# The inner rows of an expert tile, transposed by 32x32 blocks on VectorE and sixteen DMAs inside SBUF

### What does this kernel compute?

```python
x = x + attn(layernorm(x))           # per token, no sequence mixing
# _L0_ffn_ref, on layernorm(x): D = 256, F = 512, E = 8, TOP_K = 2
logits_BSE = jnp.einsum('BSD,DE->BSE', x, router_kernel_DE)
probs_BSE = jax.nn.softmax(logits_BSE.astype(jnp.float32), axis=-1)
weights_BSK, indices_BSK = jax.lax.top_k(probs_BSE, TOP_K)
norm_weights_BSK = jax.nn.softmax(weights_BSK, axis=-1)
...
gating_BSEF = jnp.einsum('BSD,EDF->BSEF', x, kernel_gating_EDF)
act_BSEF = jax.nn.silu(gating_BSEF)
up_BSEF = jnp.einsum('BSD,EDF->BSEF', x, kernel_up_EDF)
fuse_BSEF = act_BSEF * up_BSEF
down_BSED = jnp.einsum('BSEF,EFD->BSED', fuse_BSEF, kernel_down_EFD)
out_BSD = jnp.einsum('BSED,BSE->BSD', down_BSED, full_weights_BSE)
```

### What was edited?

VectorE transposes h within its 32x32 blocks into a new tile, h_blocks. SyncE then issues sixteen DMAs for each tile, each of which takes 32 partitions by 128 columns of h_blocks to other partitions of h_moved, in runs of 32 float32 (128 bytes), so that all blocks stand transposed. ScalarE and VectorE now make the high and the low part from h_moved in SBUF instead of from PSUM, two slots after h was made instead of one, with the order of the inner values permuted; the down weights are permuted on the host to match. The four TensorE transposes are gone. h_blocks is single and h_moved double; VectorE waits for the moves of tile k-1 before it writes h_blocks for tile k. A further line sets the scratch size of the software DMA queue.

```diff
...
 TILES = TOP_K * TOKENS // P + E - 1
 DUMMY = E * REGION
 DUMP = TOKENS
+B = 32
+Q = P // B

 EARLY = 6
 LOOP_FROM, LOOP_TO = 3, GROUPS - 1
...
     at[0] = moe_at
     xg_t = place("xg_t", [P, 2, 2, DC, P], f32r)
     h = place("h", [P, F], f32)
+    h_blocks = place("h_blocks", [P, F], f32)
+    h_moved = place("h_moved", [P, 2, Q, FC, B], f32)
     ht = place("ht", [P, 2, FC, P], f32r)
     y = place("y", [P, 2, D], f32)
     xg = place("xg", [P, 2, ROW], f32)
...
         w_lo = sem("w_lo")
         act_own = sem("act_own")
         dve_own = sem("dve_own")
-        passed = {nc.gpsimd: sem("pool_passed"), nc.vector: sem("dve_passed")}
+        passed = {nc.gpsimd: sem("pool_passed"), nc.vector: sem("dve_passed"), nc.sync: sem("sp_passed")}
         pad_row = sem("pad_row")
         ended = sem("ended")
         padded = sem("padded")
...
         up_done = sem("up_done")
         act_done = sem("act_done")
         h_done = sem("h_done")
-        th_done = sem("th_done")
+        blocks_done = sem("blocks_done")
+        moved = [sem(f"moved{i}") for i in range(2)]
         hh_done = sem("hh_done")
         hl_done = sem("hl_done")
         down_done = sem("down_done")
...
             q = u % 4 - n
             return 2 * (j + (q // 4)) + q % 4 // 2 + 1

-        xbank, hbank, ybank = psum[4], psum[5], psum[6]
+        xbank, ybank = psum[4], psum[6]
+
+        def moved_count(u, j, n):
+
+            q = u % 4 - n
+            return 2 * (j + (q // 4)) + q % 4 // 2 + 1
+
+        def chunks_of(part):
+
+            return ht[:, part].rearrange("p c (i s) -> p i c s", s=B)
         gates = [(z[:, 0], z[:, 1]), (z[:, 2], z[:, 3])]

         with nc.Block() as block:
...
             @block.sync
             def _(eng):
                 def slot(k, u, j):
-                    if u >= 2:
-
-                        eng.wait_ge(tx_done, k - 1)
-                        eng.wait_ge(ids_kept, k - 1)
-                    row = eng.value_load(table[0:1, 1, bass.ds(k, 1)], min_val=0, max_val=DUMMY)
-                    eng.dma_start(xg[:, u % 2], sorted_rows[bass.ds(row, P), :]).then_inc(load_row[u % 2], 16)
-
-                run_tiles(eng, slot, 0)
+                    if u < TILES:
+                        if u >= 2:
+
+                            eng.wait_ge(tx_done, k - 1)
+                            eng.wait_ge(ids_kept, k - 1)
+                        row = eng.value_load(table[0:1, 1, bass.ds(k, 1)], min_val=0, max_val=DUMMY)
+                        eng.dma_start(xg[:, u % 2], sorted_rows[bass.ds(row, P), :]).then_inc(load_row[u % 2], 16)
+                    if u >= 3:
+                        b = (u - 3) % 2
+                        if u >= 5:
+                            wait_apart(eng, hl_done, k - 4)
+                        wait_apart(eng, blocks_done, k - 2)
+                        for i in range(Q):
+                            for a in range(Q):
+                                eng.dma_start(h_moved[a * B:(a + 1) * B, b, i],
+                                              h_blocks[i * B:(i + 1) * B, a * P:(a + 1) * P]
+                                              .rearrange("p (c s) -> p c s", s=B)).then_inc(moved[b], 16)
+
+                run_tiles(eng, slot, 3)

             @block.gpsimd
             def _(eng):
...
                 def slot(k, u, j):
                     if u + 1 < TILES:
                         high_x(k + 1, u + 1)
+                    if u >= 2:
+                        b = u % 2
+                        eng.wait_ge(moved[b], 16 * Q * Q * moved_count(u, j, 2))
+                        need(eng, down_done, k - 2)
+                        A.activation(chunks_of(0), h_moved[:, b], ACT.Copy).then_inc(hh_done, 1)
                     if u < TILES:
                         eng.wait_ge(gate_done, k + 1)
-                        need(eng, th_done, k)
+                        need(eng, blocks_done, k)
                         A.activation(h[:], gates[u % 2][0], ACT.Silu).then_inc(act_done, 1)
-                    if 1 <= u <= TILES:
-                        eng.wait_ge(th_done, k)
-                        need(eng, down_done, k - 1)
-                        A.activation(ht[:, 0].rearrange("p c n -> p (c n)"), hbank, ACT.Copy).then_inc(hh_done, 1)
                     if u >= 2:

                         expert = eng.value_load(table[0:1, 0, bass.ds(k - 2, 1)], min_val=0, max_val=E - 1)
...
                 def slot(k, u, j):
                     if u + 1 < TILES:
                         low_x(k + 1, u + 1)
+                    if u >= 2:
+                        eng.wait_ge(hh_done, k - 1)
+                        V.tensor_tensor(chunks_of(1), h_moved[:, u % 2], chunks_of(0).bitcast(f32),
+                                        ALU.subtract).then_inc(hl_done, 1)
                     if u < TILES:
                         eng.wait_ge(act_done, k + 1)
                         eng.wait_ge(up_done, k + 1)
                         V.tensor_tensor(h[:], h[:], gates[u % 2][1], ALU.mult).then_inc(h_done, 1)
-                    if 1 <= u <= TILES:
-                        eng.wait_ge(hh_done, k)
-                        V.tensor_tensor(ht[:, 1].rearrange("p c n -> p (c n)"), hbank,
-                                        ht[:, 0].rearrange("p c n -> p (c n)").bitcast(f32),
-                                        ALU.subtract).then_inc(hl_done, 1)
+                        if u >= 1:
+                            eng.wait_ge(moved[(u - 1) % 2], 16 * Q * Q * moved_count(u, j, 1))
+                        eng.wait_ge(h_done, k + 1)
+                        V.transpose(h_blocks[:], h[:]).then_inc(blocks_done, 1)

                 low_x(0, 0)
-                run_tiles(eng, slot, 1)
+                run_tiles(eng, slot, 2)

             @block.tensor
             def _(eng):
...
                                 T.matmul(bank, xg_t[:, u % 2, 0, c], lo[:, w], start=False, stop=False)
                                 last = T.matmul(bank, xg_t[:, u % 2, 1, c], hi[:, w], start=False, stop=c == DC - 1)
                             last.then_inc(done, 1)
-                    if 1 <= u <= TILES:
-                        eng.wait_ge(h_done, k)
-                        need(eng, hl_done, k - 1)
-                        for c in range(FC):
-                            last = T.transpose(hbank[:, c * P:(c + 1) * P], h[:, c * P:(c + 1) * P], ident[:])
-                        last.then_inc(th_done, 1)
                     if u >= 2:
                         e = eng.value_load(table[0:1, 0, bass.ds(k - 2, 1)], min_val=0, max_val=E - 1)
                         hi, lo = (t[1][:, bass.ds(e, 1), :].rearrange("p a n -> p (a n)") for t in (high, low))
...
         a = np.moveaxis(a.reshape(*lead, n, P, width), -3, -2)
         return a.reshape(*lead, P, n * width)

+    def blocks(a):
+
+        a = np.asarray(a)
+        return a.reshape(E, Q, FC, B, D).swapaxes(1, 2).reshape(E, F, D)
+
     w = np.concatenate([L0_attn_W1, L0_attn_W2, L0_attn_W3], axis=0)
     arrays = {
         "x_in": np.asarray(L0_attn_x).reshape(TOKENS, D),
...
         "bz_in": np.concatenate([L0_attn_b1, L0_attn_b2, L0_attn_b3])[None, :],
         "router_in": chunks(L0_ffn_router_kernel_DE, DC).reshape(P, DC, E),
         "gate_up_in": np.concatenate([chunks(L0_ffn_kernel_gating_EDF, DC), chunks(L0_ffn_kernel_up_EDF, DC)], axis=-1),
-        "down_in": chunks(L0_ffn_kernel_down_EFD, FC),
+        "down_in": chunks(blocks(L0_ffn_kernel_down_EFD), FC),
     }
     arrays = {name: np.ascontiguousarray(a) for name, a in arrays.items()}
-    nc = bacc.Bacc("TRN2", target_bir_lowering=False, num_devices=1)
+    nc = bacc.Bacc("TRN2", target_bir_lowering=False, num_devices=1,
+                   dynamic_dma_scratch_size=4096)
     args = [nc.dram_tensor(name, a.shape, mybir.dt.from_np(a.dtype), kind="ExternalInput").ap()
             for name, a in arrays.items()]
     out = nc.dram_tensor("out", (TOKENS + P, D), mybir.dt.float32, kind="ExternalOutput").ap()
```

### Where does the old version spend its time?

One profiled execution on the slowest core, in us unless ns is written; L12 is line 12 of the kernel. 1 busy time (PEld: TensorE's weight loads), 2 busy tenths in 40 slices (PEclk: granted clock), 3 DMA queues, 4 the chain that ended last, 5 costly groups with the idle time before them and its releaser, 6 DMA issues.

```text
span 1058.4 us, 22064 instructions
## 1 busy us (share of the span) xinstructions
PE 933.6 (88%) x5142; PEld 788.0 (74%) x5143; DVE 481.8 (46%) x1498; ACT 443.4 (42%) x929; POOL 408.2 (39%) x446
## 2 busy tenths in 40 slices
PE   4788778688941999999999999999999999999995
PEld 3677667567730888888888888888888888887884
DVE  3777778778745333333333333333333333333331
ACT  4465746556433333333333333333333333333332
POOL 0156555645654233333333333333333333333333
PEclk9655655665555999999999999999999999999997
DMA  3244444543245133333333333333333333333332
GB/s 101 90 166 168 164 141 141 184 146 131 102 144 175 34 54 51 52 53 50 50 50 50 50 52 54 50 52 53 50 50 50 50 51 55 51 47 53 50 56 26
DMA packets 55461, 84.79 MB, mean 80 GB/s; under 512 B 7681, under 2 KB 43522, under 8 KB 55170
## 3 DMA queue, kind: packets, MB, share of 16 engines
q0 software_dynamic: 25584, 35.08, 19.6%
q1 hardware_dynamic: 29842, 49.35, 15.4%
HBM read 39.59 MB, written 44.80 MB: 80 GB/s over the span
## 4 chain that ended last, share of the span: by engine, by line
PE 60%; DMA 4%; issue 3%; ACT 0%; POOL 0%; SPq 0%; ACTq 0%; DVE 0%; POOLq 0%
PE z L1025 14%; PE z L1027 11%; PE z L1026 11%; PE bank L1043 6%; PE bank L1042 6%; PE bank L1044 6%; PE bank L1033 5%; DMA out<-y,idw 3%; PE bank L1009 3%; DMA xg<-sorted_rows 1%; ACT y L968 0%; SPq L910 0%; POOL out L930 0%; ACT ht L960 0%; ACTq L963 0%
## 5 line engine op out<-in xcount | busy, mean ns | idle before, releaser
L930 POOL DMA_INDIRECT out<-y,idw x135 | 210.2, 1557 | 147.7 <-ACT y L968 118.4
L1025 PE MATMUL z<-gate_up_hi,xg_t 128*128 x540 | 225.7, 418 | 15.2 <-issue 10.6
L991 DVE TENSOR_TENSOR h<-h,z 128x512 f32<-128x512 f32 x135 | 92.8, 687 | 314.5 <-ACT h L956 309.4
L1027 PE MATMUL z<-gate_up_hi,xg_t 128*128 x540 | 212.8, 394 | 0.0
L1026 PE MATMUL z<-gate_up_lo,xg_t 128*128 x540 | 211.7, 392 | 0.0
L956 ACT ACTIVATE h<-z 128x512 f32<-128x512 f32 x135 | 80.7, 598 | 288.9 <-PE bank L1033 286.0
L1042 PE MATMUL bank<-down_hi,ht 128*128 x540 | 163.9, 304 | 1.8 <-DVE ht L994 1.6
L363 POOL DMA_INDIRECT sorted_rows<-rows,pos x128 | 129.2, 1009 | 93.7 <-DVE pos L702 59.6
L920 POOL COPY idw<-xg 128x9 int32<-128x9 int32 x135 | 25.8, 191 | 336.6 <-DMA out<-y,idw 325.7
L1043 PE MATMUL bank<-down_lo,ht 128*128 x540 | 153.0, 283 | 0.0
L1044 PE MATMUL bank<-down_hi,ht 128*128 x540 | 152.9, 283 | 0.0
(11 more groups left out here) (136 smaller groups left out, 1294.0 us busy)
## 6 DMA issues: line engine op xcount, KB each, us to landing
xg<-sorted_rows SPq DMA_DIRECT2D x135, 132.5 KB, 2.1
x<-x_in SPq DMA_DIRECT2D x16, 512.0 KB, 4.1
out<-x SPq DMA_DIRECT2D x16, 512.0 KB, 2.7
gate_up_raw<-gate_up_in SPq DMA_DIRECT2D x12, 512.0 KB, 5.0
down_raw<-down_in SPq DMA_DIRECT2D x12, 256.0 KB, 5.6
out<-y,idw POOLq DMA_INDIRECT x135, 3.8
sorted_rows<-rows,pos POOLq DMA_INDIRECT x128
gate_up_raw<-gate_up_in SPq DMA_DIRECT2D x2, 1024.0 KB, 6.0
```

Source lines behind the costliest of these rows:

```text
L930: eng.indirect_dma_start(out, bass.IndirectOffsetOnAxis(idw[:, (u - 2) % 4, 0:1].bitcast(u32), 0), y[:, u % 2], None, compute_op=ALU.add). ...
L991: V.tensor_tensor(h[:], h[:], gates[u % 2][1], ALU.mult).then_inc(h_done, 1)
L1025: T.matmul(bank, xg_t[:, u % 2, 0, c], hi[:, w], start=c == 0, stop=False)
L1027: last = T.matmul(bank, xg_t[:, u % 2, 1, c], hi[:, w], start=False, stop=c == DC - 1)
```

### What were the times without the change?

| what | before |
|---|---|
| median of 2 runs | 1060.8 us (1060.26 to 1061.35) |
| profiled execution | 1060.42 us, its span in the trace 1058.4 us |
| TensorE matmul busy | 933.6 us, 88% of the span |
| VectorE, ScalarE, GpSimd busy | 481.8, 443.4, 408.2 us |
| stage from 380 to 1058 us: TensorE, VectorE, ScalarE busy | 651.55, 230.74, 253.05 us of 678 |
| the same stage: granted TensorE clock, mean busy share of the DMA engines | 0.99, 0.33 |
| stage from 0 to 380 us: TensorE busy, granted clock | 282.04 us, 0.65 |
| DMA packets of the whole run | 55461, 84.79 MB |

### Did it help?

The edit cost 88.3% of the run time.

The kernel with the change takes 1997.61 us (median of 2 runs, 1995.95 to 1999.27), before 1060.8 us: 1.883 times the time, with a 95% interval of 1.875 to 1.891. The added 936.8 us are 936.8 / 135 = 6.94 us a tile, so a tile takes 5.14 + 6.94 = 12.08 us on average.

The account below looks back on a forecast made before the run. The prediction took the sixteen DMAs, in a ring of transpose, issuing and landing, to bound the tile at 10.6 us instead of 5.14: 1060.8 + 135 x (10.6 - 5.14) = 1798 us, range 1640 to 2060.

Parts of the forecast that it names:

- a turn at 10.6 us: Stage of the 135 tiles: one tile with the sixteen DMAs was taken as 10.6 us, against 5.14 us before.
- the sixteen DMAs bound the tile, not TensorE: Tile stage: issuing sixteen DMAs on SyncE's queue, about 7 us, exceeds the whole earlier tile; TensorE is idle half the time.
- a ring of transpose, issues and landing: Tile stage, single h_blocks: transpose 0.7, issuing 7 and landing 2.1 follow one another, 9.8 us a tile.
- an issue takes 0.43 to 0.46 us, sixteen about 7: SyncE's queue: two DMAs in a row hold it 0.91 us, one 0.43, so sixteen take about 7 us.
- the last DMA lands after 2.1 us: End of a tile's moves: the last DMA's landing adds 2.1 us, as for a row load.
- 2048 packets of 128 bytes pass: DMA engines: a tile's 256 KB is 2048 packets, 128 per engine; at 60 ns 7.7 us, possibly slower than the ring.
- TensorE's clock falls to 5 or 6 tenths: TensorE in the tile stage: probably the first stage's clock, its 4.5 us becoming up to 9, just hidden under the ring.
- 81 us would come back if the moves were free: TensorE in the tile stage: removing four transposes of h, 0.60 us a tile, alone gives back 81 us.
- the time be 980 us: Other case: issues cost 0.1 us each, packets keep up, ring 4.4 us, TensorE bounds at 4.5 us: 980 us.

### Why was the prediction right?

The kernel slowed from 1060.8 to 1997.6 us, and the main cause is the issuing of sixteen DMAs a tile, one after the other on SyncE's queue: 9.45 us from the first issue to the last, in a turn of 12.1 us that took 5.14 us before. With four DMAs of the same bytes in the same 512-byte runs instead, the blocks' crossing between partitions left out, the kernel took 1044.8 us; with the crossing left out and sixteen DMAs it took 2014.6 us, and with sixteen DMAs of a quarter of the bytes 1991.6 us. It is the number of DMAs, not what they carry.

The prediction, 1798 us with a range of 1640 to 2060, held the time, and the mechanism it rested on is the measured one. The closeness of its number is in part luck. It put a turn at 10.6 us; the trace shows 12.12. Its issues were 3 us too short, and a landing counted too long and a term for packets that had no such effect made up 1.7 us of that. Its steps, one by one:

- That the sixteen DMAs bound the tile, not TensorE: right. TensorE fell from 60% of the chain of waits to 0%, SyncE's queue rose to 60%.
- That the single h_blocks closes a ring of transpose, issues and landing, so that they add up: right. The trace gives 0.72 + 0.10 + 9.45 + 1.82 + 0.03 = 12.12 us. But the ring itself is the smaller part. With a second h_blocks the kernel took 1941.9 us, 56 us less, because the queue was then busy without a pause for 11.66 us a tile: 10.05 of issues and 1.61 of the row load, which had been hidden.
- That an issue takes 0.43 to 0.46 us, sixteen about 7: too small, and this is the term that was mis-sized. They took 10.05 us, 0.59 each and 0.63 from one to the next. The price was read from DMAs with DRAM at one end. With the same sixteen DMAs reading from DRAM, h left out of the down product, an issue took 0.42 us and the kernel 1717.6 us; from SBUF to DRAM one takes 0.43 us in the trace of before. So 280 us of the time are owed to both ends being in SBUF. The trace of before had one such DMA, the small copy within SBUF at the start, whose issue took 0.65 us; it was not used.
- That the last DMA lands after 2.1 us: it took 1.8, counted from the start of its issue. The prediction had added it to the full sixteen issues, so it counted one issue twice. Issues and landing together were put at 7 + 2.1 = 9.1 us and took 9.45 + 1.82 = 11.27, 2.2 us more, while the issues alone were 10.05 - 7 = 3.05 us too short; the landing hid 0.9 us of that.
- That 2048 packets of 128 bytes pass, perhaps slower than the issues, for which 0.8 us a tile was added: wrong in the number and in the effect. The runs in a row are adjacent at both ends, and the queue shows 32 data packets of 512 bytes for each DMA, 512 a tile. Even with sixteen DMAs of 128 rows by 128 bytes, which made 2048 short packets a tile, the kernel took 2014.6 us, 0.9% more. The DMA engines were 24% busy in the stage after. The 0.8 us brought the forecast nearer to the time for a wrong reason: without it, it would have been 1060.8 + 135 x (9.8 - 5.14) = 1690 us.
- That TensorE's clock falls to 5 or 6 tenths, where its work takes up to 9 us, but stays hidden: right in kind, and the fall was smaller. The granted clock of the stage went from 0.99 to 0.76, and TensorE was busy 6.16 of the 12.1 us of a turn. In that turn, after 5.06 us of idle, it ran its down product at a granted clock of 0.50, the lower of its two levels (1.2 GHz; 0.21 us from one matmul to the next instead of 0.12), and the clock was 1.00 (2.4 GHz) from 1214.8 us on, after the first of the gate and up matmuls. TensorE is not on the chain.
- That 81 us would come back if the moves were free, and the time be 980 us: not reached even with few moves, for two reasons, on which the measured 1997.6 us do not rest. The 0.60 us a tile was the length of the transposes' row, but the next matmul starts 0.35 us after the first of them; by that estimate 135 x 0.35 = 47 us could come back, not 81, and the 4.5 us of work left to TensorE were nearer to 4.8. And with four DMAs a tile the kernel gained only 14 us (1044.8 against 1058.6 us beside it; ratio 0.9868, 0.9828 to 0.9908), because another chain is hardly shorter than TensorE's: GpSimd lets the adding DMA of one tile land before it copies the indices for the next, 4.96 and 5.11 us a turn, against the 5.14 us of a tile before. In that run it waited for its own DMA in every one of 114 turns and for ScalarE's result in one.

The Trainium skill, page "VectorE: DVE Perf Modes", section "Rules for kernel authors", gives TensorE for a 128x128 transpose whose result may go to PSUM, and VectorE for one within 32x32. For the 128x128 blocks the rows of this kernel agree: the four of them have a row of 0.60 us on TensorE, while the transpose within 32x32 blocks on VectorE took 0.71 us and the crossing that it leaves open 11.3 us. VectorE's 32x32 blocks were not run on another engine here.

### What carries over to other kernels?

Count the DMAs that one queue has to issue in a turn before counting bytes: each held the queue for 0.4 to 0.6 us here whatever it carried, and it is the row of an issue between the same two memories that gives the price. If the product is longer than the turn, a second buffer helps little (56 of 937 us here), since the queue is then simply full. Whether a second engine's queue could take half of the issues was not run. And before work is taken off the bounding engine, read what it costs from the start of the next instruction and not from the length of its row, and measure the next chain: here it was within 4% of the first, and removing the transposes brought 14 us in the form that was tried.

### What did the runs show of the hardware?

- The time for which SyncE's queue is held by one issue in a row of sixteen depended on where the data lay, and hardly on its size or shape: from SBUF to SBUF 0.59 us for 32 rows of 512 bytes and for 32 rows of 128 bytes, 0.60 for 128 rows of 128 bytes and of 512 bytes (four in a row there); from DRAM to SBUF 0.42 us. Two issues in a row from SBUF to DRAM took 0.43 us each in the kernel before, so of these cases only the one with both ends in SBUF is long. Why was not shown. Some 0.04 us come between two issues.
- An issue that followed no other closely was mostly shorter: 0.52 us for the first of the sixteen from SBUF to SBUF, 0.34 us for a row load from DRAM, 0.35 us for a store of x from SBUF to DRAM. The small copy within SBUF at the start, of 1.1 KB, is an exception: it stood alone and took 0.65 us, and no run tells why.
- Landing, from the start of the issue, took 1.8 us from SBUF to SBUF for 16 KB and 2.4 us for 64 KB (medians). The Trainium skill, page "DMA: Bandwidth & Descriptors", section "Anatomy of one DMA — SWDGE (gpsimd) path", puts the fixed cost of a DMA at about 2.0 us. That is said of another queue's path; the 1.8 us here are near it.
- A pattern written as four runs of 128 bytes a row, adjacent at both ends, went out as one packet of 512 bytes.
